# Weighing gathered rows on three engines: ScalarE takes one slot of each group of four from VectorE

### What does this kernel compute?

```python
N, D, H = 3125, 256, 8          # nodes, row width, heads; C = D // H = 32; 50000 edges + 3125 loops
xl = (x @ Wl).reshape(n, H, C)
xr = (x @ Wr).reshape(n, H, C)
e = leaky_relu(xl[src] + xr[dst], 0.2)
score = einsum('ehc,hc->eh', e, att)
smax = segment_max(score, dst)
ex = exp(score - smax[dst])
denom = segment_sum(ex, dst)
alpha = ex / maximum(denom[dst], 1e-16)
out = segment_sum(alpha[:, :, None] * xl[src], dst) + b
x = x + gelu(out)
```

### What does the change do?

ACT multiplies slot 2 of each group by its weights, in eight operations, one for each head of 32 elements, with the head's weight as the per-partition scale. DVE multiplies slot 3 alone in place of slots 2 and 3. POOL's share (slots 0 and 1) stays. PE waits for one semaphore more. ACT does this for the group of the next step at the end of its own step, behind the exponentials where there are any.

```diff
@@ tensor
                                 pe.wait_ge(by_pool, a + 1)
                                 pe.wait_ge(by_dve, a + 1)
+                                pe.wait_ge(by_act, a + 1)
@@ vector
                                 dve.wait_ge(exps, 2 * (a // WG) + (2 if last else 1))
-                                weigh(dve, a, 2, G, slots(a, 2, G)[:, :, D:XW] if last else EXPS[:, G * (a % WG) + 2:G * (a % WG) + G, :]).then_inc(by_dve, 1)
+                                weigh(dve, a, 3, G, slots(a, 3, G)[:, :, D:XW] if last else EXPS[:, G * (a % WG) + 3:G * (a % WG) + G, :]).then_inc(by_dve, 1)
@@ scalar
+                        def weigh_one(a):
+                            R = slots(a, 2, 3)[:, 0, :]
+                            act.wait_ge(exps, 2 * (a // WG) + 2)
+                            for h in range(H):
+                                ins = act.activation(R[:, h * C:(h + 1) * C], R[:, h * C:(h + 1) * C], ACT.Copy, scale=R[:, D + h:D + h + 1])
+                            ins.then_inc(by_act, 1)
@@ scalar, end of each step t
                                 rise(u)
                                 factor(u)
                                 exponent(u)
+                            for a in sums_at(t + 1):
+                                weigh_one(a)
```

More of the change, by code:

```diff
@@ L981, in build @@
                     sem("handed"), sem("maxima"), sem("final"), sem("shifted"), sem("exps"), sem("grown"), sem("risen"))
-                near, hots, by_pool, by_dve, summed, added, chain, set_up = (
-                    sem("near"), sem("hots"), sem("by_pool"), sem("by_dve"), sem("summed"), sem("added"), sem("chain"), sem("set_up"))
+                near, hots, by_pool, by_dve, by_act, summed, added, chain, set_up = (
+                    sem("near"), sem("hots"), sem("by_pool"), sem("by_dve"), sem("by_act"), sem("summed"), sem("added"), sem("chain"), sem("set_up"))
                 def sums_at(t):
```

### What did one profiled run look like?

One profiled execution on the slowest core, in us unless ns is written; L12 is line 12 of the kernel. 1 busy time (PEld: TensorE's weight loads), 2 busy tenths in 40 slices (PEclk: granted clock), 3 DMA queues, 4 the chain that ended last, 5 costly groups with the idle time before them and its releaser, 6 DMA issues. The chain is left out here.

```text
span 2730.1 us, 31701 instructions
## 1 busy us (share of the span) xinstructions
PE 2066.1 (76%) x7770; PEld 1434.6 (53%) x7770; DVE 1592.9 (58%) x3202; ACT 1055.1 (39%) x2798; POOL 1663.8 (61%) x1810
## 2 busy tenths in 40 slices
PE   1544555543359999669999999986669999999985
PEld 0333444433347776436666666654346666666654
DVE  9311111111136666348888888888258888888876
ACT  0122222222200003236565555553245555555553
POOL 3366666666630001658888888855658888888842
PEclk9767767777679999879999999998889999999998
DMA  3333333332359881334445444450324444444442
GB/s 90 86 103 101 105 99 100 106 100 99 91 153 265 265 265 55 99 81 113 113 111 124 113 112 112 114 102 26 99 79 112 113 113 113 112 114 112 112 88 95
DMA packets 208623, 311.81 MB, mean 114 GB/s; under 512 B 33396, under 2 KB 167542, under 8 KB 208471
## 3 DMA queue, kind: packets, MB, share of 16 engines
q0 software_dynamic: 64512, 171.82, 23.6%
q1 hardware_dynamic: 143799, 138.05, 18.5%
q10 hardware_dynamic: 160, 0.20, 0.0%
HBM read 243.75 MB, written 72.66 MB: 116 GB/s over the span
## 5 line engine op out<-in xcount | busy, mean ns | idle before, releaser
L1055 POOL DMA_INDIRECT gath<-gather_table,SRCI x880 | 850.5, 966 | 243.1 <-issue 214.8
L667 POOL DMA_INDIRECT rows_by_src<-gath,node x440 | 436.3, 992 | 236.0 <-issue 123.4
L612 PE MATMUL p_expd<-X,OHT 128*128 x880 | 289.4, 491 | 323.3 <-DVE OHT L578 151.5
L1105 PE MATMUL p_sums<-gath,OH 128*128 128x272 f32 x1760 | 471.4, 407 | 59.5 <-issue 21.1
L1074 PE MATMUL p_expd<-gath,ident 128*128 128x512 f32 x880 | 430.7, 613 | 86.5 <-DVE work L1133 41.9
L1078 PE MATMUL p_expd<-node,OHT 128*128 x1760 | 419.4, 381 | 0.0
L1105 PEld LDWEIGHTS p_sums<-gath,OH 128*128 128x128 f32 x1760 | 320.6, 192 | 184.6 <-issue 88.5
L612 PEld LDWEIGHTS p_expd<-X,OHT 128*128 128x128 f32 x880 | 210.2, 250 | 387.5 <-issue 351.5
L1078 PEld LDWEIGHTS p_expd<-node,OHT 128*128 128x128 f32 x1760 | 337.9, 192 | 143.7 <-issue 108.6
L1133 DVE SCALAR_TENSOR_TENSOR work<-p_expd,VEC 128x512 f32<-128x512 f32 x440 | 282.3, 683 | 200.1 <-PE p_expd L1078 97.7
L645 ACT ACTIVATE gath<-p_expd,node 128x256 f32<-128x256 f32 x440 | 171.8, 480 | 473.9 <-remote 295.6
(11 more groups left out here) (282 smaller groups left out, 2120.5 us busy)
## 6 DMA issues: line engine op xcount, KB each, us to landing
gath<-rows_by_src SPq DMA_DIRECT2D x122, 514.0 KB
LBC<-local_rows SPq DMA_DIRECT2D x330, 128.0 KB
gath<-gather_table,SRCI POOLq DMA_INDIRECT x880
rows_by_src<-gath,node POOLq DMA_INDIRECT x440
gather_table<-gath SPq DMA_DIRECT2D x50, 132.0 KB, 1.7
node<-gather_table SPq DMA_DIRECT2D x2, 3200.0 KB, 12.2
X<-in_x SPq DMA_DIRECT2D x1, 3072.0 KB
x<-X SPq DMA_DIRECT2D x5, 512.0 KB
```

Source lines behind the costliest of these rows:

```text
L612: ins = pe.matmul(expd[q % 2][:, g // 2, (g % 2) * D:(g % 2 + 1) * D], OHT[:, q % 2, g * P:(g + 1) * P], Xv[:, bass.ds(tiles[g // 2], 1), ...
L667: pool.indirect_dma_start(sup_d[:, :], bass.IndirectOffsetOnAxis(POSI[:, i:i + 1], 0), U[:, q % 4, g, :], None, bounds_check=EP - 1, oob_i ...
L1055: pool.indirect_dma_start(ROWS[:, i % (RING * G), 0:XW], None, tab_d[:, :], bass.IndirectOffsetOnAxis(SRCI[:, i:i + 1], 0)).then_inc(gathe ...
L1105: ins = pe.matmul(sums[k][:, 0:RW], OH[:, a % 2, g, :], slots(a, g, g + 1)[:, 0, :], start=(g % 2 == 0), stop=(g % 2 == 1))
```

### How long did it take before?

| what | value |
| --- | --- |
| median of three runs | 2730.75 us (2728.83 to 2733.51) |
| profiled execution | 2731.9 us, its span 2730.1 us |
| busy over the span: PE, DVE, ACT, POOL | 2066.1, 1592.9, 1055.1, 1663.8 us |
| busy in 1500 to 1600 us (middle of the first layer): PE, DVE, ACT, POOL | 96.14, 82.30, 57.34, 82.09 of 100 us |
| busy in 2100 to 2600 us (middle of the second layer): PE, DVE, ACT, POOL | 480.11, 416.29, 289.82, 409.52 of 500 us |
| busy in 1800 to 1850 us (end of the first layer's sums): PE, DVE, ACT, POOL | 39.64, 40.25, 26.70, 17.40 of 50 us |
| POOL, one gather's issue: mean, and idle before all 880 | 966 ns, 243.1 us |
| POOL, weighing of two slots | 1060 ns |
| DVE, weighing of two slots, in the first layer | 679 ns |

### What happened to the run time?

The edit cost 0.77% of the run time.

| | before | after |
| --- | --- | --- |
| median | 2729.79 us (2724.78 to 2736.72, 10 runs) | 2750.45 us (2742.98 to 2755.41, 9 runs) |
| ratio after to before, 95% interval | | 1.0077 (1.0063 to 1.0091): slower by 20.7 us |
| span of the profiled execution | 2730.1 us | 2745.8 us |
| busy over the span: PE, DVE, ACT, POOL | 2066.1, 1592.9, 1055.1, 1663.8 us | 2043.9, 1491.5, 1421.4, 1652.3 us |

What follows compares the result with a forecast made beforehand. The prediction took POOL to bound the edge stages' steady stretch (0 there); each layer's end costs 2 to 5 us, less about 1 from VectorE. Sum +5 us: 2736 us, range 2724 to 2762.

Steps and rivals of the forecast that it cites:

- POOL bounds the stretch, so VectorE's relief brings nothing there: Edge stages, steady stretch: POOL weighs a group every 5.98 us, its work unchanged; VectorE's 0.3 us a group becomes idle time.
- eight operations cost 0.9 to 1.6 us, 1.3 as a middle: ScalarE, each group: eight added operations at an estimated 0.11 to 0.2 us each, so 0.9 to 1.6 us.
- ScalarE has room, so the steady stretch costs nothing: Steady stretch: ScalarE, busy about 3.4 us a step, stays below 5.98 with 1.3 us more; cost 0.
- The 1.1 us of room: Step behind a chunk's exponentials: one-hot matrix done at 1520.48, sums begin at 1521.58; 1.3 us more delays PE some 0.2.
- PE's 0.9 us of idle time a chunk: Steady stretch: PE has about 0.9 us idle a chunk to catch up its delay of some 0.2 us.
- the ends of the layers cost 2 to 5 us each, less 1: Layer ends, POOL not the bound: ScalarE's extra 2.6 us a step costs 2 to 5 us, VectorE returns about 1.
- The faster one, 2724 us: Layer ends: VectorE's lighter share shortens them by more than ScalarE adds; time falls to 2724 us.
- The slower one, 2765 us: Every chunk: a scaled operation of 0.29 us costs 2.3 us a group and PE waits; about 2765 us.

### Why was the prediction right in the direction and wrong in the steady stretch?

**The main cause.** ScalarE's eight operations lie on a closed loop that runs once a chunk (four groups): exponentials, ScalarE's next one-hot matrix, PE's sums, transposes, VectorE's scans, the next exponentials. Before the change this loop took 22.4 us (the first interval of each layer, while POOL had gathered ahead), and POOL's 24.1 us hid it. The operations lengthen it by 1.84 us, 1.72 us of their own and 0.12 us until the first can start, to 24.25 us, and so it sets the pace; from the sums to the next exponentials it is 18.94 us in the first interval of either kernel. With ScalarE's part alone, VectorE's left as it was, a chunk took 24.25 us too, and the time was 1.0090 of the time before (1.0061 to 1.0120). Where the operations stand decides, not how many they are: eight operations only in the first group of a chunk, right behind the exponentials, kept 24.25 us and 2745.4 us; the same eight only in the third group left 24.1 us and 2735.1 us, with ScalarE equally busy (322 and 324 of 500 us).

**Forecast: POOL bounds the stretch, so VectorE's relief brings nothing there.** The first half was right for the kernel before. The second fell: with VectorE's part alone (nobody weighs the third slot) the time was 2716.7 us, a ratio of 0.9952 (0.9930 to 0.9974), and a chunk took 23.9 us. POOL's work was taken as fixed, but its gathers depend on what VectorE does beside them: one in each chunk took about 1.2 us instead of 1.0 while VectorE scaled the sums, and with the lighter VectorE that scaling met POOL's weighing instead, where VectorE is the one that takes longer. In the full change this gain is lost, since POOL no longer sets the pace.

**Forecast: eight operations cost 0.9 to 1.6 us, 1.3 as a middle.** They cost 1.72 us, 0.21 us apart. The lower bound came from an operation without a scale operand, the upper was set under the 0.29 us of four larger ones with such an operand; the measured value lies between those two rows but above the estimate. By the Trainium skill, ScalarE: Activation LUTs, section What ACT_TABLE_LOAD costs, an operation with immediates takes 186 ns and 0.833 ns an element, each pointer operand adds about 93 ns, and operations back to back overlap by 93 ns; for 32 elements an estimate from these figures is 213 ns apart. The trace agrees: eight in 1.72 us are 215 ns each.

**Forecast: ScalarE has room, so the steady stretch costs nothing.** This is the step that failed. The 1.1 us of room between the one-hot matrix and the sums was read rightly, but with 1.84 us in place of 1.3 PE came to wait there 0.88 us in a chunk, not 0.2. And this delay was to be made good from PE's 0.9 us of idle time a chunk. That idle time was not room inside the loop: most of it was 0.44 us behind VectorE's weighing of a chunk's last group and 0.27 us in front of a half of the third group's sums, which wait for VectorE's additions; the latter became 0.64 us after the change. The room was 24.10 less 22.41, 1.7 us, and the loop grew by 1.84: once it is longer than POOL's chunk, each round is late again. The two layers lost 6.1 and 6.0 us between the first and the 25th exponentials, about half of it in the first three chunks, in which the kernel before ran at 22.4 to 23.9 us. The prediction took POOL's pace from the middle of a layer and did not look at the start, where the loop's own length could be read.

**Forecast: the ends of the layers cost 2 to 5 us each, less 1.** The size was right: 2.8 and 3.0 us. A part of it (1.5 and 0.9 us) lies ahead of the last exponentials, as forecast. Behind them come sixteen operations, and PE's next sums wait 3.33 us for the one-hot matrix:

```profile
1849.34 0.24 ACT L1291 ACTIVATE gath<-shifted 128x64 f32<-128x64 f32 x1
1849.62 3.50 ACT L1307 ACTIVATE gath<-gath 128x32 f32<-128x32 f32 x16
...
1855.09 5.62 PE L1106 MATMUL p_sums<-gath,OH 128*128 128x272 f32 x16 [3.33 <-ACT OH L1280]
```

Yet these sums begin only 0.4 us later behind the last exponentials than before the change (1.0 us in the second layer). Another 1.0 us in either layer is in the sums themselves: the granted clock, 1.00 from 1845 to 1855 us, was 0.57 behind the wait (1855 to 1858 us, so mostly the lower of the two levels, 1.2 GHz), and sixteen products took 5.62 us, where the kernel before took 4.6 us with a wait between. The forecast had no term for this. The columns of the row are the busy time of PE, PEld, DVE, ACT and POOL, the granted clock, the DMA share and GB/s:

```profile
1855.00:1858.00 3.00, 2.91 (x7) 2.29 (x8) 0.87 (x4) 1.92 (x6) 0.00 (x0) 0.57 0.00 0
```

**The two named ways to another time.** The faster one, 2724 us, was to come from VectorE's share at the layers' ends. Nothing of it came in the full change; the gain that exists was found with VectorE's part alone, and mostly in POOL's pace. The slower one, 2765 us, had PE wait in every chunk because each operation costs 0.29 us. The wait is what happened, at 0.21 us an operation.

**The sum.** 2736 us were forecast and 2750.5 measured, within the range up to 2762. The forecast's largest chance, 0.46, was on a time within 0.2% of the kernel before; the outcome, 0.8% slower, had 0.40. That the measured time lies in the range is owed to the slower way, not to the sum: of the 14.5 us between them, about 12 are the steady stretch that was set to zero. The rest isn't placed: the two profiled executions are 15.7 us apart, the medians 20.7.

**What stays open.** With the first group of each chunk given back to VectorE the time stayed at 2743.8 us (ratio 1.0060, 1.0032 to 1.0088), though 37 of 48 chunks took 22.4 to 24.7 us; the other 11 took 25 us and more. There, with the eight operations only in the third group, and with the one-hot matrix of the sums built first, PE's signal reached the waiting engines 1.0 to 3.2 us after its matmul's recorded end, several times. The cause wasn't found. The profiled executions before and after the change have no such delay in the steady stretch.

### What carries over to other kernels?

An engine's idle share is no measure of the room that it has: follow the loop that comes round once a period, and put new work where the engine waits for others within it, not right behind the result that everybody waits for. The length of a loop that another engine hides can often be read at the start of a stage, while buffers are full: here 22.4 us against 24.1, which is 1.7 us of room, a little less than the 1.84 us by which the eight operations lengthened the loop. And price both halves of a moved piece of work alone, since a relief that is worth something alone can be worth nothing once the other half sets the pace.

### What did the runs show of the hardware?

- A gather issued by POOL took 1.16 to 1.23 us, where others in its place took 0.98 to 1.00, each time a VectorE operation with two SBUF operands (128x256, 0.43 us) had started 0.06 to 0.13 us ahead of it (22 of 22 in the first layer of the kernel before). With a start 0.18 to 0.20 us ahead it took 1.05 to 1.07 us (ScalarE's part alone), and where VectorE's operation began inside the gather, both kept their time (the kernel after). With VectorE's part alone its operation mostly began 0.4 us ahead of the end of POOL's own multiplication; there VectorE's took 0.68 to 0.73 us and POOL's its usual 1.06. The Trainium skill, SBUF — State Buffer, section Who interferes with whom, says that such an operation contends with a GpSimd instruction that reads SBUF. The trace agrees, and shows it for the issue of an indirect gather.
- PE's granted clock, 1.00 through a wait of 3.33 us, was 0.57 in the 3 us behind it; it was 0.50 and 0.53 behind two waits of 2.72 us at a layer's first sums (ScalarE's part alone, and ScalarE weighing only in the first group of a chunk), but stayed at 1.00 behind one of 2.71 us in the kernel after.
- PE's signals arrived up to 3.2 us late in stretches in which PE's records show no gap, several times in three of the kernels and never in the steady stretches of the others. No run here tells why.
